# Order of VectorE, ScalarE and GpSimd at the head of batches 1 to 3 of a decoder: rotations ahead of the recurrence and the layer norm

### Which function is being tuned?

```python
# mixer: recurrence over time, per channel
mfo = max(mx, kt + tf); e1 = exp(mx - mfo); e2 = exp(kt + tf - mfo)
out = (e1 * num + e2 * vt) / (e1 * den + e2)
mfs = max(mx + td, kt); e1s = exp(mx + td - mfs); e2s = exp(kt - mfs)
num, den, mx = e1s * num + e2s * vt, e1s * den + e2s, mfs
...
x = _layernorm(x + r * rwkv @ Wo)
# adjacency: threshold = 153rd largest of each row of sim (top_k, k = int(512 * 0.3))
x = _layernorm(x + xattn(ctx, x))
# attention
q = q * cos + _rotate_half(q) * sin ; k = k * cos + _rotate_half(k) * sin
probs = softmax(where(causal, q @ k.T / sqrt(128), min)); h = x + (probs @ v) @ wo + bo
# experts
out = h + moe(_layernorm(h))
x = _layernorm(x + out)          # "out" of each batch
```

### Which lines change?

In the first group of batches 1 to 3:

- VectorE rotates both heads first (the moments before the last of the four rotations), then does the exponents; the normalised output is written in slot 0 and no longer before the slots; the recurrence's sums move from slot 0 to slot 1, the bias on the residual from behind slot 3 into slot 2, the reciprocal from slot 2 to slot 3.
- ScalarE does the recurrence's exponentials behind the last copy of the values in slot 0, no longer between the first two swaps.
- GpSimd does all four sines before the power of the norm; its two rounds of products move into slot 0 and slot 2.
- Of the strikes, the first group has three and no longer four (in other places), and the last group one more. Batch 3 has neither recurrence nor search.

```diff
-    return ((0, (1, 1, 0, 1), (0, 0, 0, 1), 0), (3, (1, 1, 0, 1), (0, 0, 0, 3), 0), (3, (1, 1, 0, 1), (0, 0, 0, 3), 0),
-            (3, (1, 1, 0, 1), (0, 0, 0, 4), 0))[g]
+    return ((0, (1, 0, 0, 0), (0, 0, 0, 2), 0), (3, (1, 1, 0, 1), (0, 0, 0, 3), 0), (3, (1, 1, 0, 1), (0, 0, 0, 3), 0),
+            (3, (1, 1, 0, 1), (0, 0, 1, 4), 0))[g]
...
@@ gpsimd, slots_of_group
                 if g == 0:
                     sines(4 * G, 0)
                     sines(4 * G, 1)
-                    root(("out", b - 1))
                     sines(4 * G + 1, 0)
                     sines(4 * G + 1, 1)
-                if more:
+                    root(("out", b - 1))
+                elif more:
                     ev_products(4 * b + 4 + g)
...
                     if m + 2 < HEADS:
                         sines(n + 2, 0)
-                    if more and hh == 1:
+                    if more and g == hh == 0:
+                        ev_products(4 * b + 4)
+                    if more and hh == (1 if g > 0 else 2):
                         sum_products(4 * b + 4 + g)
...
@@ scalar, slots_of_group
                 if g == 0:
                     for hh in range(2):
                         swapped(G, g, hh, 0)
-                        if more and hh == 0:
-                            exponentials(4 * b + 4)
                         swapped(G, g, hh, 1)
...
                     if hh == 0:
                         values_out(3)
+                        if more and g == 0:
+                            exponentials(4 * b + 4)
...
@@ vector, slots_of_group
+                if g == 0:
+                    rotate(G, g, 0, 0)
+                    rotate(G, g, 0, 1)
+                    rotate(G, g, 1, 0)
+                    moments(h)
+                    rotate(G, g, 1, 1)
                 if more:
                     exponents(4 * k + g)
-                if g == 0:
-                    for hh in range(2):
-                        rotate(G, g, hh, 0)
-                        rotate(G, g, hh, 1)
-                        if hh == 0:
-                            moments(h)
-                    normed_to(("out", b - 1), h, fo).then_inc(s_fin, 1)
                 search(k, START)
...
+                    if g == hh == 0:
+                        normed_to(("out", b - 1), h, fo).then_inc(s_fin, 1)
                     if f"slot{hh}" in at:
                         decide(k)
-                    if more and hh == 0:
+                    if more and hh == (0 if g > 0 else 1):
                         sums(4 * k + g)
-                    if more and hh == 2:
+                    if g == 0 and hh == 2:
+                        with_bias()
+                    if more and hh == (2 if g > 0 else 3):
                         inverse(4 * k + g)
+                    if hh < 3:
+                        search(k, AFTER[hh])
                     if more and hh == 3 and g > 0:
                         gated(4 * k + g)
-                if g == 0:
-                    with_bias()
```

### What does the profiler show before the change?

The page is one execution under the profiler, slowest core; times in us unless marked ns, Lnnn a source line. Parts: engine busy times, 40 slices in busy tenths (PEclk is TensorE's granted clock), DMA queues, the critical chain, the costliest instruction groups (busy, mean ns, idle before and its releaser), DMA issues.

```text
span 1890.6 us, 22229 instructions
## 1 busy us (share of the span) xinstructions
PE 1770.7 (94%) x7392; PEld 1285.6 (68%) x7392; DVE 1332.6 (70%) x2654; ACT 975.7 (52%) x1958; POOL 675.4 (36%) x468
## 2 busy tenths in 40 slices
PE   8997998998989999999999989999999999999798
PEld 3433465766656677777767877777767877777576
DVE  6998887878787657888886478888865364453522
ACT  5656365656754454566654456556552353463222
POOL 3677433535453514243222224324312222221122
PEclk9998999999999899999999999999999999999899
DMA  7757534254374663515254542551543634242341
GB/s 293 286 203 278 221 134 171 97 195 153 104 294 153 253 234 112 167 51 173 107 223 156 202 144 89 179 166 51 195 155 136 213 122 156 77 125 102 121 152 49
DMA packets 110706, 306.71 MB, mean 162 GB/s; under 512 B 5488, under 2 KB 79600, under 8 KB 95232
## 3 DMA queue, kind: packets, MB, share of 16 engines
q1 hardware_dynamic: 108000, 286.36, 42.8%
q10 hardware_dynamic: 2592, 18.93, 2.7%
HBM read 230.82 MB, written 74.45 MB: 161 GB/s over the span
## 4 chain that ended last, share of the span: by engine, by line
PE 56%; DVE 19%; DVEq 7%; ACT 7%; POOL 5%; issue 3%; DMA 1%; ACTq 1%; POOLq 0%; SPq 0%
PE ps L1562 12%; PE ps L1564 11%; PE ps L1563 11%; PE ps L1636 6%; PE ps L1675 5%; PE ps L1543 3%; DVEq L111 2%; PE ps L1554 2%; POOL sh L571 2%; DVE PrPT L1094 2%; DVE qk L1070 2%; DVE m L108 2%; DVE wkv L1184 2%; PE ps L1744 1%; DVE nmax L1086 1%
## 5 line engine op out<-in xcount | busy, mean ns | idle before, releaser
L571 POOL TENSOR_TENSOR sh<-sh,rope 128x512 f32<-128x512 f32 x128 | 176.3, 1378 | 452.7 <-ACT sh L815 346.1
L1562 PE MATMUL ps<-xh,w 128*128 128x512 f32 x768 | 311.4, 406 | 5.0 <-ACT rc L978 2.7
L1564 PE MATMUL ps<-xh,w 128*128 128x512 f32 x768 | 300.8, 392 | 0.0
L1563 PE MATMUL ps<-xl,w 128*128 128x512 f32 x768 | 300.2, 391 | 0.0
L824 ACT ACTIVATE PrPT<-ps,nmax 128x128 f32<-128x128 f32 (+3 forms) x256 | 132.1, 525 | 119.5 <-DVE nmax L1086 119.1
L1562 PE MATMUL ps<-w,oh 128*128 128x512 f32 x448 | 184.2, 411 | 5.9 <-POOL ol L592 3.7
L776 ACT ACTIVATE signs<-tk,cand,sgn 128x512 bf16<-128x512 f32 x186 | 150.1, 809 | 63.1 <-DVE cand L1125 47.6
L1636 PE MATMUL ps<-qk 128*128 128x128 f32 (+3 forms) x512 | 171.1, 454 | 7.8 <-DVE qk L1070 7.8
L1564 PE MATMUL ps<-w,ol 128*128 128x512 f32 x448 | 176.7, 394 | 0.0
L1563 PE MATMUL ps<-w,oh 128*128 128x512 f32 x448 | 176.5, 394 | 0.0
L1562 PEld LDWEIGHTS ps<-xh,w 128*128 128x128 f32 x768 | 144.7, 188 | 38.9 <-ACT rc L978 4.8
(11 more groups left out here) (200 smaller groups left out, 3603.6 us busy)
## 6 DMA issues: line engine op xcount, KB each, us to landing
w<-w_scratch SPq DMA_DIRECT2D x60, 2048.0 KB, 8.2
w_scratch<-w SPq DMA_DIRECT2D x18, 2048.0 KB, 10.6
w<-w_scratch SPq DMA_DIRECT2D x72, 512.0 KB, 6.9
ws<-in_wset SPq DMA_DIRECT2D x36, 512.0 KB, 6.1
kvr_scratch<-h SPq DMA_DIRECT2D x48, 256.0 KB, 6.0
w_scratch<-w ACTq DMA_DIRECT2D x6, 2048.0 KB, 12.1
wkv<-kvr_scratch SPq DMA_DIRECT2D x16, 768.0 KB, 5.1
qk<-in_wset ACTq DMA_DIRECT2D x10, 512.0 KB, 6.2
```

The costliest lines, as they stand in the source:

```text
L571: tt(sh[:, a, :], sh[:, a, :], rope[:, 1, :], ALU.mult).then_inc(s_rs, 1)
L1562: mm(dst, ah, bh, start=start, stop=False, skip_group_check=True)
L1563: mm(dst, ah, bl, start=False, stop=False, skip_group_check=True)
L1564: ins = mm(dst, al, bh, start=False, stop=stop, skip_group_check=True)
```

### How fast was the old version?

| | |
|---|---|
| time, median of 3 runs | 1892.65 us (1892.45 to 1892.97) |
| profiled execution | 1892.42 us, its span 1890.6 us, mean granted clock 0.979 |
| TensorE matmuls busy | 1770.7 us (94%) |
| VectorE busy | 1332.6 us (70%) |
| ScalarE busy | 975.7 us (52%) |
| GpSimd busy | 675.4 us (36%) |
| chain that ended last | PE 56%, DVE 19%, DVEq 7%, ACT 7%, POOL 5% |

### Faster or slower?

Run time stayed within half a per cent, up by 0.36%.

The changed kernel takes 1900.06 us (median of 7 runs, 1894.55 to 1907.81) against 1892.97 us of the kernel before in the same comparison: a ratio of 1.0036, 95% interval 1.0022 to 1.005. It is slower by 0.36%. The forecast was 1879.8 us, between 1876.3 and 1885.5.

What follows compares the result with a forecast made beforehand. TensorE, busy 94% of the span, was taken to bound the kernel. 10.6 us of waits and 4.3 us of clock, less 2 us coming back, gave 12.9 us of gain: 1879.8 us, between 1876.3 and 1885.5.

Steps and rivals of the forecast that it cites:

- TensorE's waits at the head would go: Head of batches 1 and 2: TensorE's wait of 5.3 us for rotated heads goes, 10.6 us in two batches.
- The slow clock would go with the stop: Behind the head's stop in batches 1 and 2: the low granted clock goes too, 4.3 us in both.
- Batch 3 would give nothing: Head of batch 3: it has no such stop, so no gain.
- The give-back: Slots of the first group: exponentials, products and sums carried there cost 1 us a batch, 2 us in all.
- one strike fewer in the first group: First group: one strike fewer pays for most of what comes back, leaving 1 us a batch to take off.
- The strongest way to the other side: Slots: VectorE late at maxima, bias and reciprocal; TensorE waits over 2 us in eight slots, some 19 us, 1897 us; slower 0.04.

### Why was the prediction wrong?

**The main cause.** The change does remove TensorE's stop at the head of batches 1 and 2, and it loses all of it again in the slots behind (the stretch of one head each, of which a group has four, counted from 0). There VectorE must take the maxima of a head's scores and normalise its probabilities before TensorE can transpose them. The change put other VectorE work in front of that, in the first group at places where GpSimd's products run at the same time and slow it down. In the first group TensorE then waits 6.2 us a batch for the normalised probabilities (0.9 before), with the granted clock down to 0.57 and 0.63 behind the two waits of batch 1. In the last group a strike ahead of the last maxima costs 2.05 us a batch. A strike is one round of the threshold search, two passes over a 128x512 tile. Three runs bear this out. With only the head reordered, and everything else where the kernel before has it, the kernel took 1884.68 us, a ratio of 0.9943 (0.9923 to 0.9962), and the first groups 81.1 and 82.7 us against 86.5 and 85.3. With the change whole but GpSimd's products of that group left out, the first groups took 77.1 us and not 86.9 and 87.8 (one execution). With the strike taken out of the last group, that group took 61.2 and 61.3 us and not 63.3.

**TensorE's waits at the head would go: right.** Forecast were 5.3 us in each of two batches, from the second head's query standing behind the moments, the power of the norm and the exponentials. The changed kernel has no wait there; the query is rotated 7.4 us after VectorE's last addition of the batch before (698.3 less 690.9), where it was 17.6 us before the change (712.8 less 695.2).

**The slow clock would go with the stop: right at the head, wrong for the kernel.** It does stay at 1.00 at the head, but the new stops bring it down again: in batch 1 it was 0.57 over 4 us and 0.63 over 4 us, 3.2 us lost, against 2.9 us forecast as gained there, and in batch 2 2.6 us behind the first new stop alone, against 1.5. A clock that comes back where a stop goes counts as a gain only if no stop comes in its place.

**Batch 3 would give nothing: nearly right.** Its first group went from 79.11 to 78.72 us.

**The give-back was put at 1 us a batch: the step that failed.** The forecast added up 14.9 us of gain in two batches, 10.6 us of waits and 4.3 us of clock, and took off 2 us for the work that now lies in the slots. The only row read for that term was VectorE's busy time in the slots, 27.6 of 31 us, and it was taken as room enough. The groups came out 6.6 us longer in all, so over 21 us were given back. They have two parts.

- *Late without any moved work.* With the head alone reordered, the first groups fell by 5.4 and 2.6 us, 8.1 us and not 14.9. The waits at the head were gone, but VectorE came late in slot 1, and TensorE waited 3.1 us for the probabilities there in each batch; in batch 2 the granted clock stood at 0.54 to 0.60 for 4 us behind it, so that nothing of the clock was gained.
- *The moved work.* Against that kernel the change whole costs 5.8 and 5.1 us in the first groups and 2.0 us in each last group, 14.9 us (that the gain was forecast at the same figure is chance).

Two readings of the traces point to the moved work's price.

- *What stands ahead of the maxima, slot by slot.* The forecast counted one strike fewer in the first group as paying for most of the rest. But the strike only moved to slot 2 of the last group, straight in front of the maxima of slot 3, and a strike of 1.46 us cost 2.05 there. The four additions of the bias moved from behind slot 3, where no maxima follow, to a place ahead of the maxima of slot 3. With the bias put back, the first groups fell by 3.5 and 1.8 us, and the wait of 2.7 us in slot 3 was gone. Without the 2.85 us of the normalised output in slot 0, the wait in slot 1 fell from 3.46 to 0.31 us.
- *What runs on GpSimd at that time.* The forecast put down nothing for VectorE's instructions becoming longer. The four additions of the bias (two operands in SBUF, the on-chip memory) took 3.59 us at their old place, 6.81 us beside GpSimd's products and a sine, and 2.43 to 2.49 us with nothing beside them. The normalised output took 2.85 us with the products and 1.91 without, the addition that ends a rotation 1.74 and 0.69. GpSimd pays too: its products took up to 1.72 us beside the bias additions and 1.27 where they did not have to wait. The Trainium skill ("SBUF — State Buffer", section "Who interferes with whom") says that a VectorE instruction with two SBUF inputs contends with a GpSimd instruction that reads SBUF, and that whichever issues first holds the shared port pair for its whole length. By that rule additions and products take turns, and the trace agrees: four additions in 6.81 us, 1.7 us each, beside products and a sine of 1.5 to 1.7 us; and the rotation's addition that began 0.08 us behind a product of 1.27 us took 1.74 us, while the product kept its 1.27.

**The strongest way to the other side was named, with the wrong shape.** It had VectorE late at the maxima and again at bias and reciprocal, with over 2 us in each of eight slots, 19 us in all; a slower kernel was given a chance of 0.04. The size was near what was given back, but it came from two waits in a first group, of 3.46 and 2.73 us, with the clock behind them, and from one strike in each last group, which that way did not have. The first groups ended at +0.3 and +2.5 us, the last at +2.1 twice.

**What stays open.** In slot 0 of the changed kernel VectorE stood still for 4.16 us for ScalarE's swap (2.98 us before), and on ScalarE the exponentials, 1.92 us, which the change moved there, ran ahead of that swap. No run put them back alone, so their share in the wait of slot 1 is not shown; nor is that of the moved sums and reciprocal. And with strike and bias both put back the trace is shorter by 7.8 us in the groups concerned, but the timed ratio to the kernel before was 1.0025 (1.0005 to 1.0045), not lower than with either put back alone (1.0007 and 1.0012). The granted clock tells where the time went: its median over ten runs was 0.973, against 0.977 for the change whole, and its trace is some 12 us longer in code that no edit touched. What brought the clock down there is not known. The same kind of spread moved the end of batch 0, the same code throughout, between 690.9 and 698.1 us in the profiled executions, and it hides differences of a few us.

### What carries over to other kernels?

Work taken off a critical spot goes somewhere: before calling it free, write down for each place it moves to which result the bounding engine needs next and how long the engine's list is in front of it; a mean busy share does not tell that. Price VectorE's work on SBUF operands by whether GpSimd is busy at the new place, since here the same four additions cost 2.4 or 6.8 us. When a reordering has a part that removes a wait and parts that only make room, try the first part alone: here it was 0.57% faster, and the whole 0.36% slower.

### What did the hardware show that was not expected?

VectorE's additions of 128x512 float32 with both operands in SBUF took 0.6 us each alone (2.43 us for four) and 1.7 us beside GpSimd's products, 2.8 times as long. The scaling of the probabilities, one tensor operand, was slowed too: two pieces of 128x384 or more took 0.81 us in a quiet stretch and 2.71 us beside a sine and a remainder (`head_lo`) of GpSimd. With the bias put back, the same wait of 3.46 us was followed by a granted clock of 1.00 in batch 1 and of 0.50 in batch 2 of one execution, so a stop of TensorE had no fixed price in clock here.
